# Moving the next rows' statistics one group later, and two transposes ahead, in a state-space mixer kernel

## The chip, the cores and the metric

The kernel runs on one NeuronCore of a Trainium2 chip. The metric is the device time of one launch in microseconds (us), the median over runs; less is better. TensorE is called PE, VectorE DVE, ScalarE ACT, GpSimd POOL and SyncE SP, as in the profile.

## The reference

The input `u` is 4 sequences of 4096 rows of 512 numbers. Each row is normalised, and the normalised rows feed two branches whose outputs are added to `u`:

```
xn   = (u - mean(u)) / sqrt(var(u) + eps)
proj = xn @ W_in.T                    # z, x, B, C, dt, A, trap, angles
a    = g * exp(A * dt) + trap / 2     # one decay per head and row, g = 1 - trap / 2
h    = a * h + x * (g * dt * rot(B))  # scan over the rows, 32 heads of 32 x 64
y    = (h . rot(C) + D * x) * silu(z)
out  = u + y @ W_out.T + ffn(xn)      # ffn: 64 small functions of one projection
```

## The kernel before

The 4096 rows of each sequence are worked through in 32 iterations of 128 rows (`it`), the four sequences (`NB = 4`) side by side. An iteration has a main part and a tail. The main part goes over 8 groups of four heads (`g = 0` to 7, `NG = 8`); each group has two halves (`i = 0, 1`), and the half number is `n = 2 g + i + 1`. The tail sums the outputs of the iteration and makes what the next one needs from its projections.

Every engine has its own program, written out by hand in order, and waits on counting semaphores. `pre` is true in all iterations but the last: it says that there are next rows to prepare. What one group does, in the order of the engines:

- PE: `products` (L1117, 32 small matmuls for a half's score tiles), then `rotate` (L1180) and `project` (L1087, 12 matmuls) for the next group, `to_heads` (L1162), `outputs` (L1136 and L1145), `products` again, `turn_x` (L1152), more `rotate` and `project`, `outputs`, and the feature matmuls (L1237).
- DVE: `scores` (L846, two tiles), `head` (L819: it reads the PSUM bank `dB` that `rotate` wrote, and frees it for the next `rotate`), `update_state` (L869), `combine` (L860 and L863), `hidden` (L879: one unit of the ffn branch, both inputs in SBUF), `head`, `scores`, `scale_x` (L830), `head`, `combine`, `silu` (L837).
- ACT: the exponentials of the score tiles (`exp_diff`, L545), the sigmoid, copies out of PSUM, and `hidden`'s first step.
- POOL: `finish` of the group before (L458, L461, L464), `bar` (L472, the causal mask on a decay tile, which waits for that tile's DMA), and the fading of the state (L487).
- SP: all DMAs, in one queue. In the main part it first issues decay tiles 3 to 6 and `res`, then `load_u` (L331), 1 MB of next rows into `xn`, then the further decay tiles.

The next rows are prepared inside the main part. `statistics(it + 1, entries)` (L781 and L785) reads two of the four sequences' rows of `xn` and waits for the DMA of `load_u` (semaphore `u_in`); it stands between the two `head` calls of groups 1 and 2. ACT's `norm` follows at the end of group 3, DVE's `refine` in group 4, DVE's `norm` (L803) in groups 5 and 6. In group 7 PE transposes the normalised rows in four blocks of 128 columns (`turn_u`, L1192) into the PSUM banks of `xt_bank`; ACT makes each block's high half `x_hi` (`high_half`, L590), DVE the low half `x_lo` (`low_half`, L809). The tail's first `project` needs all four. `feat_bank` says into which bank a group's feature matmuls go.

In the rows below, `xn` is that buffer of rows, `arena` and `ld` hold decay tiles, heads and outputs, `four` is the PSUM tensor with the banks `y0`, `y1`, `dA` and `dB`, and `bank` stands for any of `gp0`, `gp1`, `cA` and `cB`.

Of the kernel before, what the change touches and what calls it, by code (L numbers as in the profile page):

```python
# [32 lines left out]
DM, KD = 512, 4  # L33
# [3 lines left out]
NG = NH // HG  # L37
# [33 lines left out]
def hidden_units(g):  # L71

    return range(HIDDEN_UPTO[g - 1] if g else 0, HIDDEN_UPTO[g])
# [38 lines left out]
def mixer(nc, u, w_in, w_out, w_ffn, pcols, bout, mh_bias, consts, out, n_iter):  # L112
    with ExitStack() as ctx:
# [90 lines left out]
        gp0, gp1, cA, cB = banks  # L204
        four = ctx.enter_context(nc.psum_tensor("four", [P, 4 * TOK], F32))
        y0, y1, dA, dB = (four[:, k * TOK:(k + 1) * TOK] for k in range(4))
        cbank, ybank = (cA, cB), (y0, y1)
        xt_bank = (gp0, gp1, dB, gp0)

        def head_bank(g, q, which):  # L210

# [1 line left out]

        def feat_bank(g):

            return gp1 if g == NG - 1 else gp0

        def rows_of(j, b):

# [521 lines left out]
        def _(dve):  # L741
# [35 lines left out]
            def statistics(n, entries):  # L777

                dve.wait_ge(u_in.sem, u_in.at(n, 1))
                for b in entries:  # L780
                    nc.vector.bn_stats(stats[:, b, :], xn[:, b, :]).then_inc(bn1.sem, 1)  # L781
                for b in entries:
                    dve.wait_ge(bn1.sem, bn1.at(n, b + 1))
                    dve.sem_inc(dve_step, 1)
                    nc.vector.bn_aggr(mv[:, b, :], stats[:, b, :]).then_inc(bn2.sem, 1)  # L785
# [20 lines left out]
            def low_half(n, k):  # L806

                dve.wait_ge(hi_ok.sem, hi_ok.at(n, k + 1))
                nc.vector.tensor_tensor(x_lo[:, k, :], xt_bank[k][:, :], x_hi[:, k, :], ALU.subtract).then_inc(lo_ok.sem, 1)  # L809
# [23 lines left out]
            def silu(it, g):  # L833

                dve.wait_ge(sig_ok.sem, sig_ok.at(it, 3 * g + 3))
                dve.wait_ge(y_ok.sem, y_ok.at(it, g - 1))
                nc.vector.scalar_tensor_tensor(out=gate[:, g % 2, :], in0=gp1[:, :], scalar=ds_col, in1=sig[:, :],  # L837
                                               op0=ALU.mult, op1=ALU.mult).then_inc(gate_ok.sem, 1)

            def scores(it, n):  # L840

                dve.wait_ge(cb_mm.sem, cb_mm.at(it, n))
                dve.wait_ge(exp_ok.sem, exp_ok.at(it, n))
                tiles = decay(n).rearrange("p (q j) (b t) -> p q (j b) t", j=2, b=2)
                for bank, v in ((cA, tiles[:, :, 0::3, :]), (cB, tiles[:, :, 1:3, :])):
                    m = nc.vector.tensor_tensor(v, bank[:, :].rearrange("p (q j t) -> p q j t", q=2, j=2), v, ALU.mult)  # L846
                m.then_inc(s_mul.sem, 1)

            def combine(it, g, i):

                n = 2 * g + i + 1
                half = slice(i * 256, i * 256 + 256)
                dve.wait_ge(y_mm.sem, y_mm.at(it, n))
                dve.wait_ge(e_in[g % 2].sem, e_in[g % 2].at(it, g // 2 + 1))
                if i == 0:
                    dve.wait_ge(ysum_ok.sem, ysum_ok.at(it, g))
                step = 256 + (1 - i) * TOK + i * T
                start = i * TOK + 256
                inter = four[:, start:start + 2 * step].rearrange("p (b c) -> p b c", b=2)[:, :, 0:T]
                nc.vector.tensor_tensor(yc[:, half].rearrange("p (b t) -> p b t", b=2), inter,  # L860
                                        ecum[:, g % 2, half].rearrange("p (b t) -> p b t", b=2), ALU.mult).then_inc(t1_ok.sem, 1)
                dve.wait_ge(t1_ok.sem, t1_ok.at(it, n))
                nc.vector.tensor_tensor(yc[:, half], ybank[i][:, 0:256], yc[:, half], ALU.add).then_inc(yc_ok.sem, 1)  # L863
# [18 lines left out]
            def main(it, pre):  # L882
                for g in range(NG):
                    scores(it, 2 * g + 1)
                    if g == 0:
                        silu(it, 0)
                    if g + 1 < NG:
                        head(it, g + 1, 0, 0)
                        if 1 <= g < 3 and pre:
                            statistics(it + 1, range(2 * g - 2, 2 * g))  # L890
                        if NG - 3 <= g < NG - 1 and pre:
                            b = 2 * (g - NG + 3)
                            norm(it + 1, range(b, b + 2))
                        head(it, g + 1, 0, 1)
                    elif pre:
                        low_half(it + 1, 0)
                    if g:
                        update_state(it, g - 1)
                    combine(it, g, 0)
                    if g + 1 < NG:  # L900
                        for j in hidden_units(g):
                            hidden(it, j)
                        head(it, g + 1, 1, 0)
                    scores(it, 2 * g + 2)
                    if g + 1 < NG:
                        scale_x(it, g + 1)
                        if g == NG - 4 and pre:
                            refine(it + 1)
                        head(it, g + 1, 1, 1)
                    else:  # L910
                        if pre:
                            for k in range(1, KD):
                                low_half(it + 1, k)
                        for j in hidden_units(g):
                            hidden(it, j)
                    combine(it, g, 1)
                    if g + 1 < NG:
                        silu(it, g + 1)
# [161 lines left out]
        def _(pe):  # L1080
# [103 lines left out]
            def turn_u(n, k):  # L1184

                pe.wait_ge(normed.sem, normed.at(n, NB))
                if k == 2:
                    pe.wait_ge(ms_ln.sem, ms_ln.at(n - 1, 1))
                if k == 3:
                    pe.wait_ge(lo_ok.sem, lo_ok.at(n, 1))  # L1190
                for b in range(NB):
                    m = nc.tensor.transpose(xt_bank[k][:, b * T:(b + 1) * T], xn[:, b, k * P:(k + 1) * P], const("ident"))  # L1192
                m.then_inc(xt_mm.sem, 1)

            def main(it, pre):
                n = it + 1
                for g in range(NG):
                    products(it, 2 * g + 1)
                    if g:
                        pe.wait_ge(fs_ok.sem, fs_ok.at(it, g))  # L1200
                    else:
                        pe.wait_ge(xs_ok.sem, xs_ok.at(it, 2))
                    if g + 1 < NG:
                        rotate(it, g + 1, 0, 0)
                        project(gp0, (g + 1) * P).then_inc(x_mm.sem, 1)
                    elif pre:
                        turn_u(n, 0)
                    if g + 1 < NG:
                        rotate(it, g + 1, 0, 1)
                    if g:  # L1210
                        pe.wait_ge(gate_ok.sem, gate_ok.at(it, g + 1))
                        to_heads(it, g - 1)
                    outputs(it, 2 * g + 1)
                    products(it, 2 * g + 2)
                    if g + 1 < NG:
                        turn_x(it, g + 1)
                        rotate(it, g + 1, 1, 0)
                    if g + 1 < NG:
                        pe.wait_ge(gate_ok.sem, gate_ok.at(it, g + 1))
                        pe.wait_ge(state_ok.sem, state_ok.at(it, g))  # L1220
                        project(gp1, DI + (g + 1) * P).then_inc(z_mm.sem, 1)
                        rotate(it, g + 1, 1, 1)
                    elif pre:
                        pe.wait_ge(state_ok.sem, state_ok.at(it, g))
                        for k in range(1, KD):
                            turn_u(n, k)
                    outputs(it, 2 * g + 2)

                    if g + 1 < NG:
                        pe.wait_ge(xs_ok.sem, xs_ok.at(it, 2 * g + 4))  # L1230
                    else:
                        pe.wait_ge(state_ok.sem, state_ok.at(it, g))
                        if pre:
                            pe.wait_ge(lo_ok.sem, lo_ok.at(n, 2))
                    pe.wait_ge(ft_ok.sem, ft_ok.at(it, 1))
                    for b in range(NB):
                        m = mm(feat_bank(g)[0:NF, b * P:(b + 1) * P], feat_t[:, b, :], xs[:, g % 2, 1, b, :], start=True,  # L1237
                               stop=True, skip_group_check=True)
                    m.then_inc(f_mm.sem, 1)
# [162 lines left out]
```

## Time and profile before

| | |
|---|---|
| median of 3 runs | 4549.38 us (4548.07 to 4550.45) |
| the profiled execution | 4551.73 us |
| its span, first to last instruction | 4549.9 us |
| mean granted clock of TensorE | 0.996 of 2.4 GHz |
| PE busy | 4358.6 us, 96% |
| DVE busy | 3853.4 us, 85% |
| ACT busy | 3173.1 us, 70% |
| POOL busy | 1977.1 us, 43% |

The busy share counts matmuls whose ends are modelled and that overlap, so 96% does not say that PE is at its peak. The profiled execution lies 2.35 us above the median of the timed runs.

### The profile page before, as it was taken

How to read it: one execution, taken by the hardware profiler on the slowest of the kernel's cores; microseconds unless marked ns; L12 is line 12 of the kernel's file. 1: busy time of each engine (PE TensorE's matmuls, PEld its weight loads, DVE VectorE, ACT ScalarE, POOL GpSimd, SP SyncE). 2: the span in 40 equal slices, each digit the busy share in tenths (PEclk: the TensorE clock that was granted, in tenths of full speed). 3: DMA queues.
4: the chain of work that ended last, by engine and by line, in shares of the span. 5: the costliest groups of instructions: out<-in, count | busy, mean ns of one | idle time of the engine just before them, and what ended most of it. 6: DMA issues, size and time to landing. Idle time of an engine off the chain costs nothing.

```text
span 4549.9 us, 145875 instructions
## 1 busy us (share of the span) xinstructions
PE 4358.6 (96%) x53952; PEld 2801.6 (62%) x53952; DVE 3853.4 (85%) x6716; ACT 3173.1 (70%) x7560; POOL 1977.1 (43%) x1676
## 2 busy tenths in 40 slices
PE   1899999999999999999999999999999999999999
PEld 0566666666666666666666666666666666666666
DVE  6888888888888888888888888888888888888886
ACT  3677777677776777776777777777767777767775
POOL 3444344444445444444444454443444344444444
PEclk9999999999999999999999999999999999999999
DMA  4333323333223333223333233332233322333322
GB/s 114 96 120 101 101 69 101 123 113 100 84 80 115 120 108 100 70 94 123 119 100 96 74 103 123 109 100 79 87 119 120 104 99 68 101 123 113 100 87 75
DMA packets 364085, 458.32 MB, mean 101 GB/s; under 512 B 15267, under 2 KB 277667, under 8 KB 362915
## 3 DMA queue, kind: packets, MB, share of 16 engines
q1 hardware_dynamic: 363622, 450.86, 30.8%
q8 instruction: 448, 7.34, 0.6%
q14 instruction: 15, 0.12, 0.0%
HBM read 413.05 MB, written 37.75 MB: 99 GB/s over the span
## 4 chain that ended last, share of the span: by engine, by line
PE 64%; DVE 14%; issue 8%; DMA 7%; SPq 4%; ACT 2%; DVEq 1%; ACTq 0%; POOL 0%
PE bank L1087 21%; DMA xn<-in_u_dram 7%; PE bank L1117 6%; PE four L1258 5%; PE four L1251 5%; PE four L1250 5%; PE bank L1237 5%; PE four L1136 3%; PE four L1180 3%; DVE ld L846 2%; DVE arena L830 2%; PE four L1145 2%; PE bank L1162 2%; ACT ld L545 2%; PE bank L1152 2%
## 5 line engine op out<-in xcount | busy, mean ns | idle before, releaser
L545 ACT ACTIVATE ld<-ld,gw 128x128 f32<-128x128 f32 x3072 | 935.8, 389 | 52.3 <-POOL ld L472 50.7
L1087 PE MATMUL bank<-x_hi,w_hi 128*128 128x512 f16 x2304 | 876.9, 381 | 7.8 <-DVE yc L1027 5.3
L1087 PE MATMUL bank<-x_lo,w_hi 128*128 128x512 f16 x2304 | 875.1, 380 | 0.0
L1087 PE MATMUL bank<-x_hi,w_lo 128*128 128x512 f16 x2304 | 875.1, 380 | 0.0
L487 POOL TENSOR_TENSOR state<-state,dec 128x256 f32<-128x256 f32 x256 | 161.7, 632 | 1094.2 <-PE four L1145 1084.7
L472 POOL TENSOR_SCALAR_AFFINE_SELECT ld<-ld 128x1024 f32<-128x1024 f32 x384 | 430.1, 1128 | 446.3 <-DMA ld<-cum_all 446.3
L846 DVE TENSOR_TENSOR ld<-bank,ld 128x512 f32<-128x512 f32 x768 | 492.9, 683 | 109.4 <-PE bank L1117 109.3
L560 ACT ACTIVATE sig<-bank,scales 128x512 f32<-128x512 f32 x256 | 175.9, 687 | 573.1 <-PE bank L1087 572.8
L1117 PE MATMUL bank<-arena 64*64 64x128 f32 x16384 | 565.6, 275 | 3.0
L1117 PEld LDWEIGHTS bank<-arena 64*64 64x64 f32 x16384 | 442.5, 132 | 101.0 <-issue 73.1
L494 POOL TENSOR_TENSOR res<-res,bout_bc 128x512 f32<-128x512 f32 x128 | 174.7, 1365 | 750.7 <-DMA res<-in_u_dram 750.7
L819 DVE SCALAR_TENSOR_TENSOR arena<-four,scales,bshare 128x512 f32<-128x512 f32 x512 | 381.2, 744 | 103.2 <-PE four L1180 101.0
L819 DVE SCALAR_TENSOR_TENSOR arena<-four,scales,cshare 128x512 f32<-128x512 f32 x512 | 381.3, 745 | 93.0 <-PE four L1180 92.9
L1250 PE MATMUL four<-wo_hi,arena_r 128*128 128x512 f32 x1024 | 422.6, 413 | 1.0 <-ACT arena_r L577 1.0
L1180 PE MATMUL four<-trig_h,rot 98*128 98x256 f16 x2048 | 386.0, 274 | 32.8 <-DVE arena L819 26.8
L458 POOL TENSOR_SCALAR arena<-x_t,pc 128x512 f32<-128x512 f32 x256 | 406.8, 1589 | 0.0
L1251 PE MATMUL four<-wo_r,arena_r 128*128 128x512 f32 x1024 | 403.9, 394 | 0.0
L1087 PEld LDWEIGHTS bank<-x_hi,w_lo 128*128 128x128 f16 x2304 | 225.0, 98 | 274.9 <-issue 3.2
L1087 PEld LDWEIGHTS bank<-x_hi,w_hi 128*128 128x128 f16 x2304 | 224.6, 97 | 239.7 <-issue 21.8
L1087 PEld LDWEIGHTS bank<-x_lo,w_hi 128*128 128x128 f16 x2304 | 226.1, 98 | 211.3 <-issue 2.5
L461 POOL TENSOR_TENSOR arena<-arena,yc 128x512 f32<-128x512 f32 x256 | 326.7, 1276 | 67.7 <-DVE yc L863 48.9
L464 POOL TENSOR_TENSOR arena<-arena,gate 128x512 f32<-128x512 f32 x256 | 328.2, 1282 | 21.1 <-issue 1.1
(169 smaller groups left out, 8772.0 us busy)
## 6 DMA issues: line engine op xcount, KB each, us to landing
ld<-cum_all SPq DMA_DIRECT2D x384, 512.0 KB, 4.7
ecum<-ecum_all SPq DMA_DIRECT2D x256, 256.0 KB
arena<-cum_all SPq DMA_DIRECT2D x128, 512.0 KB, 6.7
xn<-in_u_dram SPq DMA_DIRECT2D x32, 1024.0 KB, 10.4
res<-in_u_dram SPq DMA_DIRECT2D x128, 256.0 KB, 5.5
out_dram<-res SPq DMA_DIRECT2D x128, 256.0 KB, 2.1
arena<-in_w_in_dram SPq DMA_DIRECT2D x4, 1216.0 KB, 9.0
wo<-in_w_out_dram SPq DMA_DIRECT2D x1, 2048.0 KB
```

What stands on the lines that cost most here:

```text
L458: nc.gpsimd.tensor_scalar(y[:, g, :], x_t[:, g % 2, :], col("D", g), None, ALU.mult).then_inc(dx_ok.sem, 1)
L461: nc.gpsimd.tensor_tensor(y[:, g, :], y[:, g, :], yc[:, :], ALU.add).then_inc(ysum_ok.sem, 1)
L464: nc.gpsimd.tensor_tensor(y[:, g, :], y[:, g, :], gate[:, g % 2, :], ALU.mult).then_inc(y_ok.sem, 1)
L472: nc.gpsimd.affine_select(out=v, in_=v, compare_op=ALU.is_ge, fill=BARRED, base=0, pattern=[[0, 2 * HG], [1, T]], channel_multiplier=-1).t ...
L545: e = nc.scalar.activation(v, v, ACT.Exp, bias=gw[:, 2 * i + b, h:h + 1])
L819: nc.vector.scalar_tensor_tensor(out=dst[:, g % 2, q, :], in0=bank[:, :], scalar=bias_down, in1=base[:, :], op0=ALU.mult, op1=ALU.add).the ...
L846: m = nc.vector.tensor_tensor(v, bank[:, :].rearrange("p (q j t) -> p q j t", q=2, j=2), v, ALU.mult)
L1087: m = mm(bank[:, :], w[:, k, c0:c0 + P], x[:, k, :], start=(k == 0 and i == 0), stop=(k == KD - 1 and i == 2))
L1117: m = mm(cbank[j ^ b][part:part + T // 2, (2 * q + j) * T:(2 * q + j + 1) * T], bh[r, g % 2, q, tok + part:tok + part + T // 2], ch[r, g % ...
L1180: m = mm(into[:, :, e, :], rot[0:NR, which, 2 * g + q, e:e + 2, :].rearrange("p j n -> p (j n)"), angles[:, :, e, :], start=True, stop=Tru ...
L1250: mm(bank[:, :], y_hi[k][:, tok:tok + T], wo_hi[:, k, :], start=(k == 0), stop=False)
L1251: mm(bank[:, :], y_hi[k][:, tok:tok + T], wo_r[:, k, :], start=False, stop=False)
```

## The change

Three things are done. The two calls of `statistics` move from groups 1 and 2 to groups 2 and 3, with the same entries. In group 7 PE turns blocks 0 and 1 ahead of `to_heads` and `outputs`, where it turned block 0 alone, and blocks 2 and 3 later; for that, block 1 goes into `dB` and block 2 into `gp1`, which swaps the two, and the feature matmuls of group 7 go into `dB`. DVE's low half of block 0 stands behind `update_state` and `combine`, where it stood ahead of them.

```
-        xt_bank = (gp0, gp1, dB, gp0)
+        xt_bank = (gp0, dB, gp1, gp0)
...
-            return gp1 if g == NG - 1 else gp0
+            return dB if g == NG - 1 else gp0
...
-                        if 1 <= g < 3 and pre:
-                            statistics(it + 1, range(2 * g - 2, 2 * g))
+                        if 2 <= g < 4 and pre:
+                            statistics(it + 1, range(2 * g - 4, 2 * g - 2))
...
                         head(it, g + 1, 0, 1)
-                    elif pre:
-                        low_half(it + 1, 0)
                     if g:
                         update_state(it, g - 1)
                     combine(it, g, 0)
+                    if g + 1 == NG and pre:
+                        low_half(it + 1, 0)
...
-                if k == 2:
+                if k == 1:
                     pe.wait_ge(ms_ln.sem, ms_ln.at(n - 1, 1))
...
                     elif pre:
-                        turn_u(n, 0)
+                        for k in range(2):
+                            turn_u(n, k)
...
-                        for k in range(1, KD):
+                        for k in range(2, KD):
                             turn_u(n, k)
```

On DVE, in group 1 of the main part, between the two `head` calls (L819) and up to the `hidden` units, there stood before:

```order
L819 SCALAR_TENSOR_TENSOR arena<-four,scales,bshare 128x512
L779 ISA
L781 BN_STATS stats<-xn 128x6 x2
...
L818 REGISTER_ALU
L819 SCALAR_TENSOR_TENSOR arena<-four,scales,cshare 128x512
L866 REGISTER_ALU
L869 TENSOR_TENSOR state<-bank,state 128x256
L860 TENSOR_TENSOR yc<-four,ecum 128x256
```

and now, at the same place:

```order
L819 SCALAR_TENSOR_TENSOR arena<-four,scales,bshare 128x512
L818 REGISTER_ALU
L819 SCALAR_TENSOR_TENSOR arena<-four,scales,cshare 128x512
L866 REGISTER_ALU
L869 TENSOR_TENSOR state<-bank,state 128x256
L860 TENSOR_TENSOR yc<-four,ecum 128x256
L863 TENSOR_TENSOR yc<-four,yc 128x256
L879 SCALAR_TENSOR_TENSOR acc<-relu,pc,acc 128x256 x2
```

The wait for the rows' DMA and the four instructions behind it are gone from group 1; they stand at the same place of groups 2 and 3.

On PE, in group 7, from the first `products` (L1117) to the second `outputs` (L1136), there stood before:

```order
L1117 MATMUL bank<-arena 64x128 x15
L1192 MATMUL bank<-cst,xn 128x128 [waits normed,fs_ok]
L1192 MATMUL bank<-cst,xn 128x128 x3
L1162 MATMUL bank<-feat,mh 64x2x32 [waits fs_ok,gate_ok]
...
L1136 MATMUL four<-ld,arena 32x128 [waits xs_ok,state_ok,yc_ok,s_mul]
...
L1192 MATMUL bank<-cst,xn 128x128 [waits normed,state_ok]
...
L1192 MATMUL four<-cst,xn 128x128 [waits ms_ln,normed]
...
L1192 MATMUL bank<-cst,xn 128x128 [waits lo_ok,normed]
```

and now:

```order
L1117 MATMUL bank<-arena 64x128 x15
L1192 MATMUL bank<-cst,xn 128x128 [waits normed,fs_ok]
...
L1192 MATMUL four<-cst,xn 128x128 [waits ms_ln,normed]
...
L1162 MATMUL bank<-feat,mh 64x2x32 [waits fs_ok,gate_ok]
...
L1136 MATMUL four<-ld,arena 32x128 [waits xs_ok,state_ok,yc_ok,s_mul]
...
L1192 MATMUL bank<-cst,xn 128x128 [waits normed,state_ok]
...
L1192 MATMUL bank<-cst,xn 128x128 [waits lo_ok,normed]
```

One block more stands ahead of `to_heads` (L1162) and the first `outputs`; one less between the second `products` and the second `outputs`.

On DVE, in group 7, from the first `scores` (L846) on, there stood before:

```order
L846 TENSOR_TENSOR ld<-bank,ld 128x2x256
L809 TENSOR_TENSOR x_lo<-bank,x_hi 128x512 [waits hi_ok]
L869 TENSOR_TENSOR state<-bank,state 128x256 [waits faded,h_mm]
L860 TENSOR_TENSOR yc<-four,ecum 128x256 [waits ysum_ok,e_in1,y_mm]
L863 TENSOR_TENSOR yc<-four,yc 128x256 [waits t1_ok]
L842 REGISTER_ALU
L846 TENSOR_TENSOR ld<-bank,ld 128x2x2x128 [waits exp_ok,cb_mm]
```

and now:

```order
L846 TENSOR_TENSOR ld<-bank,ld 128x2x256
L869 TENSOR_TENSOR state<-bank,state 128x256 [waits faded,h_mm]
L860 TENSOR_TENSOR yc<-four,ecum 128x256 [waits ysum_ok,e_in1,y_mm]
L863 TENSOR_TENSOR yc<-four,yc 128x256 [waits t1_ok]
L809 TENSOR_TENSOR x_lo<-bank,x_hi 128x512 [waits hi_ok]
L842 REGISTER_ALU
L846 TENSOR_TENSOR ld<-bank,ld 128x2x2x128 [waits exp_ok,cb_mm]
```

The low half of block 0 has moved behind `combine`, and still stands ahead of the second `scores`.

## Rows read from the trace of the kernel before

**Rows 1.** The page's chain that ended last, shares of the span by line

```profile
PE bank L1087 21%; DMA xn<-in_u_dram 7%; PE bank L1117 6%; PE four L1258 5%; PE four L1251 5%; PE four L1250 5%; PE bank L1237 5%; PE four L1136 3%; PE four L1180 3%; DVE ld L846 2%; DVE arena L830 2%; PE four L1145 2%; PE bank L1162 2%; ACT ld L545 2%; PE bank L1152 2%
```

**Rows 2.** Waits of the whole run: total us, times, longest us

```profile
DVE stats L781 <- DMA xn<-in_u_dram: 94.0, 32, 6.8
POOL arena L472 <- DMA arena<-cum_all: 122.0, 32, 4.1
```

**Rows 3.** PE timeline, products: start us, us, engine, line, operation

```profile
270.05 1.10 PE L1117 MATMUL bank<-arena 64*64 64x128 f32 x32
...
1930.35 1.10 PE L1117 MATMUL bank<-arena 64*64 64x128 f32 x32
...
1942.19 1.10 PE L1117 MATMUL bank<-arena 64*64 64x128 f32 x32
...
1956.58 1.10 PE L1117 MATMUL bank<-arena 64*64 64x128 f32 x32
...
1968.97 1.10 PE L1117 MATMUL bank<-arena 64*64 64x128 f32 x32
...
2068.65 1.10 PE L1117 MATMUL bank<-arena 64*64 64x128 f32 x32
...
4423.06 1.10 PE L1117 MATMUL bank<-arena 64*64 64x128 f32 x32
```

**Rows 4.** DVE timeline, group 1 of iteration 14; in brackets the idle before

```profile
1943.37 1.29 DVE L846 TENSOR_TENSOR ld<-bank,ld 128x512 f32<-128x512 f32 x2 [0.50 <-PE bank L1117]
...
1948.03 1.29 DVE L781 BATCH_NORM_STATS2 stats<-xn 128x6 f32<-128x512 f32 x2 [2.71 <-DMA xn<-in_u_dram]
```

**Rows 5.** PE timeline, the same group

```profile
1950.38 0.39 PE L1180 MATMUL four<-trig_h,rot 98*128 98x256 f16 x2 [0.76 <-DVE arena L819]
...
1954.34 0.65 PE L1136 MATMUL four<-ld,arena 128*32 128x128 f32 x16 [0.57 <-DVE ld L846]
```

**Rows 6.** DVE timeline, group 2's statistics and then group 3

```profile
1959.63 1.28 DVE L781 BATCH_NORM_STATS2 stats<-xn 128x6 f32<-128x512 f32 x2
...
1973.25 0.75 DVE L819 SCALAR_TENSOR_TENSOR arena<-four,scales,cshare 128x512 f32<-128x512 f32 x1 [1.15 <-PE four L1180]
...
1974.89 0.43 DVE L860 TENSOR_TENSOR yc<-four,ecum 128x256 f32<-128x256 f32 x1 [0.56 <-PE four L1145]
...
1975.69 1.61 DVE L879 SCALAR_TENSOR_TENSOR acc<-relu,pc,acc 128x256 f32<-128x256 f32 x2
```

**Rows 7.** DVE timeline, group 1 of the last iteration, up to group 2

```profile
4436.48 1.29 DVE L846 TENSOR_TENSOR ld<-bank,ld 128x512 f32<-128x512 f32 x2 [0.95 <-PE bank L1117]
...
4442.01 2.18 DVE L879 SCALAR_TENSOR_TENSOR acc<-relu,pc,acc 128x256 f32<-128x256 f32 x2
...
4449.53 0.69 DVE L846 TENSOR_TENSOR arena<-bank,arena 128x512 f32<-128x512 f32 x1 [0.18 <-PE bank L1117]
```

**Rows 8.** POOL timeline, L464 and masks: iteration 14, then the last

```profile
1947.81 1.28 POOL L464 TENSOR_TENSOR arena<-arena,gate 128x512 f32<-128x512 f32 x1
1949.04 1.09 POOL L472 TENSOR_SCALAR_AFFINE_SELECT arena<-arena 128x1024 f32<-128x1024 f32 x1
...
4441.41 1.28 POOL L464 TENSOR_TENSOR arena<-arena,gate 128x512 f32<-128x512 f32 x1 [1.08 <-issue]
```

**Rows 9.** DVE timeline, group 1 of the first iteration

```profile
150.77 0.42 DVE L860 TENSOR_TENSOR yc<-four,ecum 128x256 f32<-128x256 f32 x1 [2.52 <-POOL arena L461]
```

**Rows 10.** DVE timeline, group 7 of iteration 14

```profile
2022.54 0.69 DVE L809 TENSOR_TENSOR x_lo<-bank,x_hi 128x512 f16<-128x512 f32 x1 [1.07 <-ACT x_hi L590]
...
2023.47 0.41 DVE L860 TENSOR_TENSOR yc<-four,ecum 128x256 f32<-128x256 f32 x1
...
2024.26 1.28 DVE L846 TENSOR_TENSOR ld<-bank,ld 128x512 f32<-128x512 f32 x2
```

**Rows 11.** PE timeline, group 7 of iteration 14

```profile
2024.10 0.60 PE L1192 MATMUL four<-cst,xn 128*128 128x128 f32 x4
...
2025.60 0.65 PE L1136 MATMUL four<-ld,arena 128*32 128x128 f32 x16 [0.46 <-DVE ld L846]
```

## The prediction

> **What bounds the kernel now.** I read the chain of work that ended last first. Most of it is PE, with project (L1087) as its largest line, so PE's order is the backbone. One share does not belong there: 7% of the span is the DMA of the next rows into `xn` [rows 1]. A transfer can stand in such a chain only where an engine ran dry for it. The list of waits says where: DVE's statistics waited for that DMA 94.0 us in 32 times [rows 2]. One of the 32 is the first fill ahead of the loop and is the longest at most, 6.8 us, so 31 stalls share at least 87 us, 2.8 us each.
>
> A wait of DVE costs what PE loses by it, so next comes the PE timeline at the starts of `products` [rows 3]. Iteration 14 starts at 1930.35 and the next at 2068.65, 138.30 us apart. Its group 1 runs from 1942.19 to 1956.58, 14.39 us; its group 2 from there to 1968.97, 12.39 us. The two groups have the same work on PE. From the start of iteration 2 (270.05) to that of the last (4423.06) there are 30 periods, 138.43 us each. I take it that the surplus over iteration 14 lies in group 1, whose length hangs on a DMA; then group 1 is 14.52 us on average, 2.13 us above group 2.
>
> In group 1 DVE idles 2.71 us ahead of the statistics [rows 4]. Of this PE sees 0.76 us in front of the next `rotate`, whose bank the late `head` had not freed, and 0.57 us in front of `outputs`, whose score tile came late [rows 5]; the rest of the surplus is in project and weight loads around them. So 2.7 us of idle DVE become 2.0 us of late PE.
>
> **The change, part by part.** *The statistics leave group 1.* The stall goes. In iteration 14 the rows land at 1948.03, and the statistics would now be asked for where group 2's are, at 1959.63 less 2 us, some 9 us after the landing [rows 4, 6]. No stall remains, also where the DMA is a few us later. At the most the gain is 2.13 us for each of 30 iterations, 64 us.
>
> *What group 1 is without statistics* can be read in the last iteration, which has no next rows. Its group 1 from `scores` to `scores` is 13.05 us (4436.48 to 4449.53) and not 12.39: an excess of 0.66 us. The pair of `hidden` units there spans 2.18 us [rows 7], against 1.61 us in group 3 [rows 6]. POOL tells why. `hidden` starts 5.53 us after `scores`, and L464 on POOL had started 4.93 us after `scores` [rows 7, 8]; the first unit ends only after it, the second after the mask that follows. In iteration 14 L464 starts 4.44 us after `scores` [rows 4, 8], 0.49 us earlier, and ends at 5.72, still behind 5.53. The pair would then end 0.49 us earlier and the excess be 0.17 us. If L464 ended just ahead of 5.53, the first unit would meet a mask of 1.09 us at its beginning, and the excess would be near 1.05 us (0.17, less the 0.19 by which L464 ends too late, and 1.09 for the mask). POOL's place is set by a mask that waits for its own DMA, 3.81 us on average [rows 2], and this moves from iteration to iteration, so both kinds will occur. Today the late DVE misses POOL's operations and nothing of this shows. Bounds for the mean excess are 0 and 1.05 us; I take 0.5, in the middle, since iteration 14 lies right beside the edge.
>
> The Trainium skill ("SBUF — State Buffer", section "Who interferes with whom") says that a VectorE instruction with two SBUF inputs and a GpSimd instruction that reads SBUF exclude each other for the whole instruction, and that one with a single SBUF input is not concerned. The trace agrees for L879, as the 2.18 us above show. Taken at its word, each `hidden` that meets POOL pays in full; with the last iteration's 0.66 us everywhere the sum below would be 4505 us.
>
> *The statistics come to group 3.* The pair takes 1.28 us and a little for the aggregates [rows 6]; I take 1.55 us. Group 3 has idle DVE at that place: 1.15 us ahead of the second `head` and 0.56 us ahead of `combine`, both waiting for PE [rows 6], together 1.71 us. The 1.55 us fit with 0.16 us to spare, and `combine` starts when it did. Group 2 carries a pair of statistics before and after the change, at 12.39 us. Without that cover the cost would be 1.55 us in each iteration. Bounds: nothing, and 0.3 us for semaphores that I have not counted; I take nothing. What waits for the statistics, ACT's `norm` at the end of group 3, comes about 8 us later.
>
> *The first iteration.* Its group 1 is long for another reason: `combine` waits there for POOL's L461 until 150.77 [rows 9], and would do so without statistics. Gain nothing.
>
> *Group 7 on DVE.* The low half of block 0 leaves a place where DVE idled 1.07 us for ACT, and `combine` now waits for PE's first `outputs` instead. Before, `combine` began at 2023.47 and the second `scores` at 2024.26, 0.79 us later [rows 10]. Now the low half stands between them, 0.69 us by its row [rows 10] and some 0.60 us from its start to the next operation's, an estimate. So if `combine` can begin 0.60 us earlier, the second `scores` stays where it was. PE's first `outputs` would have been ready for a `combine` 0.5 to 0.7 us ahead of 2023.47; one turned block ahead of it takes at most 0.60 us [rows 11], a part of it in time that PE waits anyway. The second `outputs`, which waited 0.46 us for this `scores` [rows 11], follows it. Bounds for the shift: 0.1 us earlier and 0.5 us later; I take nothing, as the two terms are of one size. The low halves 1 to 3 stay behind the second `scores`, and their high halves are ready no later, since block 1 is turned earlier. The bank swap itself moves no work.
>
> *Sum.* 30 times (2.13 - 0.50) is 49 us. Against the profiled execution's 4551.7 us this gives 4502.8; the median of the timed runs lies 2.3 us lower, 4500.5 us, 1.07% less than 4549.4.
>
> **The rivals.** *All of it is gained (4485 us).* POOL's operations lie beside `hidden` in all iterations. For it: group 2 at 12.39 us. Against it: the last iteration and iteration 14. Chance 0.12.
>
> *Most of it is given back in groups 1 and 3 (4516 to 4525 us).* Excess near 1.05 us in nearly every group 1, and up to 0.3 us in group 3: 30 times (2.13 - 1.05) is 32 us, with group 3 it is 24. For it speaks that L464's end is only 0.19 us behind the start of `hidden` in a typical iteration. Chance 0.15; a further 0.06 for 4525 to 4540 us, this together with a later group 7.
>
> *The wait changes its name (4545 to 4552 us).* Behind the 1 MB of rows the decay tiles 7 and 8 stand in the same queue; if a mask or `scores` of groups 2 and 3 waits for them as long as the statistics did, nothing is gained. Against it: the only long mask wait on `arena` is the one ahead of group 1 [rows 2], and group 2 runs at 12.39 us now right after the landing. Chance 0.05.
>
> *Slower, by the loop in group 7 (about 4562 us).* Block 3 goes into the bank of block 0, so PE's last transpose waits for block 0's low half, which is now behind `combine`, which waits for PE's first `outputs`. PE's second `outputs` stands behind that transpose, and all of the tail behind it. I place this low half at about 2024.2, with the transpose over 1.3 us ahead of the second `outputs` at 2025.60 less its own 0.6. From 0.7 us of lateness on it costs, and it decides from 1.6 us a period on. At 2.0 us for 31 iterations it is 62 us lost against 49 gained. Nothing in the rows makes it that late. Chance 0.04.
>
> **How the numbers follow.** The forecast has the remaining 0.58; its own range, excess 0.1 to 0.9 us, is 4488 to 4513 us. The range reaches from the full gain, 4485, to 4522, inside the third case; left out are the upper cases with some 0.17. A difference under 0.2%, 9 us, could hardly be told from none. Faster by more than that: 0.58, 0.12, 0.15 and 0.06, together 0.91; within it 0.05; slower 0.04.
>
> **What the changed kernel's profile would show.** The wait of the statistics for the DMA falls from 94 us to the first one of up to 6.8 us, and the DMA's 7% leaves the chain. Group 1 from `products` to `products` is 12.4 to 13.4 us and differs between iterations; its `hidden` pair spans 1.1 to 2.2 us, longer where POOL's L464 or mask is under way. Groups 2 and 3 stay within 0.1 us. The stretch from group 7 to the next group 0 stays within 0.3 us. The prediction is wrong if group 1 stays above 13.5 us, if group 3 grows by more than 0.3 us, or if PE waits in group 7 ahead of the last transpose for `x_lo`.

## The result and the profile after

| | before | after |
|---|---|---|
| median | 4547.33 us (6 runs, 4543.95 to 4550.45) | 4505.14 us (6 runs, 4502.00 to 4506.81) |
| profiled execution | 4551.73 us | 4505.69 us |
| span | 4549.9 us | 4503.8 us |

The ratio after to before is 0.9907, with a 95% interval of 0.9897 to 0.9917: 0.9% less time. Forecast were 4500.5 us and a range of 4485 to 4522.

The page's chain that ended last, shares of the span by line, of the changed kernel (some lines of code have moved by one):

```profile
PE bank L1087 26%; PE bank L1117 8%; PE four L1259 5%; PE four L1251 5%; PE four L1252 5%; PE four L1136 5%; PE bank L1238 5%; PE four L1180 4%; PE four L1145 3%; PE bank L1162 3%; DVE ld L846 2%; DVE arena L830 2%; PE bank L1152 2%; DVE arena L819 2%; DVE arena L846 2%
```

The DMA of the rows, 7% in [rows 1], is gone from the lines shown, and PE's own lines have taken its place. The waits over the whole run, total us, times, longest us:

```profile
POOL arena L472 <- DMA arena<-cum_all: 119.8, 32, 4.3
...
DVE yc L860 <- POOL arena L461: 7.8, 8, 2.5
PEld bank L1192 <- DVE x_lo L809: 7.8, 30, 0.3
...
DVE stats L781 <- DMA xn<-in_u_dram: 6.7, 1, 6.7
```

Of the 32 waits of the statistics [rows 2] one is left, the first fill. POOL's mask still waits for its own DMA as before. New are seven of the eight waits of `combine` (L860) for POOL's L461, 5.3 us together without the longest: where the mask's DMA is late, POOL is late, and now DVE is there early enough to notice. New is also a wait of PE in group 7: the last turned block (L1192) waits for the low half of block 0 (L809).

The starts of `products` on PE, for iteration 3, whose group 1 is the shortest kind, and iteration 11, whose group 1 is the longest; each pair is the start of group 1 and of group 2:

```profile
421.96 1.10 PE L1117 MATMUL bank<-arena 64*64 64x128 f32 x32
...
434.52 1.10 PE L1117 MATMUL bank<-arena 64*64 64x128 f32 x32
...
1516.81 1.10 PE L1117 MATMUL bank<-arena 64*64 64x128 f32 x32
...
1530.31 1.10 PE L1117 MATMUL bank<-arena 64*64 64x128 f32 x32
```

Group 1 took 12.56 us in the one and 13.50 in the other; it was 14.39 in [rows 3]. Taken over the same 30 iterations of both traces, from the starts of these rows, the groups are:

| us, mean of iterations 2 to 31 | before | after |
|---|---|---|
| group 0 | 11.84 | 11.84 |
| group 1 | 14.53 | 12.96 (12.57 to 13.50) |
| group 2 | 12.39 | 12.39 |
| group 3 | 12.49 | 12.49 |
| groups 4, 5, 6 | 12.55, 12.57, 12.39 | 12.55, 12.58, 12.39 |
| group 7 to the next group 0 | 49.66 | 49.59 |
| period | 138.43 | 136.79 |

Two expectations below have 12.52 and 12.61 us for groups 4 and 5 after the change; from the starts of `products` they are 12.55 and 12.58. 30 times 1.64 us is 49.3 us. The part of the program ahead of iteration 2 was 3.5 us longer in this execution (iteration 2 began at 273.50 and not at 270.05), which leaves the 46 us by which the two profiled executions differ.

DVE and POOL in group 1 of iteration 11, where group 1 was long:

```profile
1517.99 1.29 DVE L846 TENSOR_TENSOR ld<-bank,ld 128x512 f32<-128x512 f32 x2 [0.50 <-PE bank L1117]
...
1522.73 0.43 DVE L860 TENSOR_TENSOR yc<-four,ecum 128x256 f32<-128x256 f32 x1 [0.56 <-PE four L1145]
...
1523.53 2.64 DVE L879 SCALAR_TENSOR_TENSOR acc<-relu,pc,acc 128x256 f32<-128x256 f32 x2
```

```profile
1522.33 1.29 POOL L464 TENSOR_TENSOR arena<-arena,gate 128x512 f32<-128x512 f32 x1
1523.56 1.10 POOL L472 TENSOR_SCALAR_AFFINE_SELECT arena<-arena 128x1024 f32<-128x1024 f32 x1
1524.60 1.28 POOL L472 TENSOR_SCALAR_AFFINE_SELECT ld<-ld 128x1024 f32<-128x1024 f32 x1
```

and in iteration 3, where it was short:

```profile
423.14 1.29 DVE L846 TENSOR_TENSOR ld<-bank,ld 128x512 f32<-128x512 f32 x2 [0.50 <-PE bank L1117]
...
428.67 1.70 DVE L879 SCALAR_TENSOR_TENSOR acc<-relu,pc,acc 128x256 f32<-128x256 f32 x2
```

```profile
427.51 1.28 POOL L464 TENSOR_TENSOR arena<-arena,gate 128x512 f32<-128x512 f32 x1
428.73 1.36 POOL L472 TENSOR_SCALAR_AFFINE_SELECT arena<-arena 128x1024 f32<-128x1024 f32 x1
```

In both the two `hidden` units (L879) come 5.54 us after `scores` (L846). A unit that POOL holds ends 0.28 us after POOL's operation. In iteration 11 the first unit is held by the first mask (it ends 0.28 us behind the mask's end at 1524.66), the second by the next mask: the pair spans 2.64 us. In iteration 3 the first unit gets in ahead of the first mask, and only the second is held: 1.70 us. In both rows the mask begins just behind the first unit, 0.03 us in iteration 11 and 0.06 in iteration 3, and the rows of L464 and the mask overlap by some 0.05 us, so the rows alone don't say to the last hundredth who came first. POOL was 0.03 us further on in the one than in the other (L464 at 4.34 and 4.37 us after `scores`), so 0.03 us of POOL decide over 0.94 us of DVE. The end of the pair explains the group. Over the 30 iterations the length of group 1 is 12.39 us plus the time by which the pair ends later than 7.04 us after `scores`, with a correlation of 0.9999: the pair ends 8.18 us after it in iteration 11 and 7.23 in iteration 3. The kernel before obeys the same line in 29 of the 30 iterations (the other, iteration 27, is 0.8 us longer still): its pair in iteration 14 ended 9.05 us after `scores` and its group took 2.00 us over 12.39 [rows 3, 4].

Group 7 of iteration 14 after the change, on DVE and then on PE:

```profile
2004.76 1.29 DVE L846 TENSOR_TENSOR ld<-bank,ld 128x512 f32<-128x512 f32 x2 [0.50 <-PE bank L1117]
2006.37 0.42 DVE L869 TENSOR_TENSOR state<-bank,state 128x256 f32<-128x256 f32 x1 [0.32 <-PE bank L1162]
2007.37 0.42 DVE L860 TENSOR_TENSOR yc<-four,ecum 128x256 f32<-128x256 f32 x1 [0.58 <-PE four L1145]
...
2008.17 0.68 DVE L809 TENSOR_TENSOR x_lo<-bank,x_hi 128x512 f16<-128x512 f32 x1
2008.77 1.28 DVE L846 TENSOR_TENSOR ld<-bank,ld 128x512 f32<-128x512 f32 x2
```

```profile
2008.23 1.33 PE L1192 MATMUL bank<-cst,xn 128*128 128x128 f32 x8
2010.10 0.65 PE L1136 MATMUL four<-ld,arena 128*32 128x128 f32 x16 [0.54 <-DVE ld L846]
```

DVE's 1.07 us of waiting for ACT [rows 10] have become 0.32 and 0.58 us of waiting for PE. From the first to the second `scores` it takes 4.01 us; it was 4.09 (2020.17 to 2024.26 in the trace before). That is the 0.07 us of the table.

The row of 8 matmuls is two blocks, and they do not follow each other without a break: the last block begins at 2008.91, 0.30 us after the matmul before it, where 0.11 us is usual, and 0.06 us after the low half of block 0 has ended (2008.85). So PE does wait there for `x_lo`, some 0.2 us, in every one of the 31 iterations that have next rows. It costs nothing, as the block is over 0.54 us before PE goes on, which waits for `scores`.

### The profile page after: what moved, and what is told of

Its sections match the earlier page's. It is cut to its first block, busy times and chain, and to the rows that moved or that the text cites. A ratio compares the mean times of both kernels' runs of the same rounds, so it can differ in the third digit from the quotient of the medians.

```text
span 4503.8 us, 145875 instructions
## 1 busy us (share of the span) xinstructions
PE 4352.6 (97%) x53952; PEld 2804.7 (62%) x53952; DVE 3883.9 (86%) x6716; ACT 3175.8 (71%) x7560; POOL 1991.2 (44%) x1676
## 4 chain that ended last, share of the span: by engine, by line
PE 77%; DVE 14%; issue 5%; ACT 1%; DMA 1%; SPq 1%; DVEq 0%; POOL 0%; ACTq 0%; POOLq 0%
PE bank L1087 26%; PE bank L1117 8%; PE four L1259 5%; PE four L1251 5%; PE four L1252 5%; PE four L1136 5%; PE bank L1238 5%; PE four L1180 4%; PE four L1145 3%; PE bank L1162 3%; DVE ld L846 2%; DVE arena L830 2%; PE bank L1152 2%; DVE arena L819 2%; DVE arena L846 2%
## 5 line engine op out<-in xcount | busy, mean ns | idle before, releaser
L846 DVE TENSOR_TENSOR ld<-bank,ld 128x512 f32<-128x512 f32 x768 | 492.4, 682 | 109.5 <-PE bank L1117 109.4
L1117 PE MATMUL bank<-arena 64*64 64x128 f32 x16384 | 565.2, 275 | 2.7
L1117 PEld LDWEIGHTS bank<-arena 64*64 64x64 f32 x16384 | 442.4, 132 | 100.6 <-issue 72.8
L819 DVE SCALAR_TENSOR_TENSOR arena<-four,scales,bshare 128x512 f32<-128x512 f32 x512 | 380.6, 743 | 105.2 <-PE four L1180 103.2
L819 DVE SCALAR_TENSOR_TENSOR arena<-four,scales,cshare 128x512 f32<-128x512 f32 x512 | 380.6, 743 | 93.0 <-PE four L1180 93.0
L458 POOL TENSOR_SCALAR arena<-x_t,pc 128x512 f32<-128x512 f32 x256 | 407.0, 1590 | 0.0
L461 POOL TENSOR_TENSOR arena<-arena,yc 128x512 f32<-128x512 f32 x256 | 326.8, 1277 | 67.7 <-DVE yc L863 48.9
L464 POOL TENSOR_TENSOR arena<-arena,gate 128x512 f32<-128x512 f32 x256 | 328.3, 1282 | 21.2 <-issue 1.2
## 6 DMA issues: line engine op xcount, KB each, us to landing
xn<-in_u_dram SPq DMA_DIRECT2D x32, 1024.0 KB, 10.4
```

Of the source, the lines that this page charges most:

```text
L458: nc.gpsimd.tensor_scalar(y[:, g, :], x_t[:, g % 2, :], col("D", g), None, ALU.mult).then_inc(dx_ok.sem, 1)
L461: nc.gpsimd.tensor_tensor(y[:, g, :], y[:, g, :], yc[:, :], ALU.add).then_inc(ysum_ok.sem, 1)
L464: nc.gpsimd.tensor_tensor(y[:, g, :], y[:, g, :], gate[:, g % 2, :], ALU.mult).then_inc(y_ok.sem, 1)
L819: nc.vector.scalar_tensor_tensor(out=dst[:, g % 2, q, :], in0=bank[:, :], scalar=bias_down, in1=base[:, :], op0=ALU.mult, op1=ALU.add).the ...
L1117: m = mm(cbank[j ^ b][part:part + T // 2, (2 * q + j) * T:(2 * q + j + 1) * T], bh[r, g % 2, q, tok + part:tok + part + T // 2], ch[r, g % ...
```

## The experiments

Each was timed beside runs of the kernel before on the same chip; the ratio to them is given, with the length of the groups from its trace.

**The two parts apart.** The statistics alone, on the kernel before:

```
-                        if 1 <= g < 3 and pre:
-                            statistics(it + 1, range(2 * g - 2, 2 * g))
+                        if 2 <= g < 4 and pre:
+                            statistics(it + 1, range(2 * g - 4, 2 * g - 2))
```

> The kernel before with one part of the change: the statistics in groups 2 and 3, group 7 as it was. If the whole gain comes from the stall of group 1, group 1 is about 12.96 us on average as in the changed kernel, group 7 to the next group 0 stays at 49.66 us, and the time is 4505 us plus 31 times 0.08, about 4507.6. If the two parts need each other (the rival), it is 4515 us or more.

Measured: 4505.17 us, ratio 0.9897 (0.9881 to 0.9914); group 1 13.07 us, group 7 to the next 49.67. And all the rest of the change without it (the banks, `turn_u` and `low_half` as in the diff, the statistics in groups 1 and 2):

```
-                        if 2 <= g < 4 and pre:
-                            statistics(it + 1, range(2 * g - 4, 2 * g - 2))
+                        if 1 <= g < 3 and pre:
+                            statistics(it + 1, range(2 * g - 2, 2 * g))
```

> The kernel before with the other part: two blocks turned ahead and the first low half behind combine in group 7, the statistics still in groups 1 and 2. If the parts are independent, the stretch from group 7 to the next group 0 is 49.58 us as in the changed kernel and the time is 2 to 3 us under that of before. A rival in which group 7 carries a real part of the gain would make it 10 us or more shorter.

Measured: 4548.54 us, ratio 0.9995 (0.9986 to 1.0005); group 1 14.47 us, group 7 to the next 49.59. The gain is the statistics' alone. Group 7 gives its 0.07 to 0.08 us in the trace, too little for the timed runs.

**What the cover in group 3 is worth.** On the changed kernel, all four statistics in group 3:

```
-                        if 2 <= g < 4 and pre:
-                            statistics(it + 1, range(2 * g - 4, 2 * g - 2))
+                        if g == 3 and pre:
+                            statistics(it + 1, range(NB))
```

> The changed kernel with all four statistics in group 3, none in group 2. Cover theory: group 3 has 1.71 us of idle DVE at that place; four statistics with their aggregates take 3.1 us, so combine is 1.4 us late; the hidden unit then comes behind POOL's masks and takes 0.48 and not 1.03 us, which gives half of it back. Group 3 becomes 13.1 us (from 12.49), the time 4505 plus 31 times 0.6, about 4524 us. If DVE's idle time in a group is worth nothing to PE (the rival), the time stays at 4505; if it is paid in full, without what the masks give back, it is 4543.

Measured: 4511.11 us, ratio 0.9913 (0.9897 to 0.9930); group 3 12.77 us, group 1 12.88. DVE in group 3 of iteration 3:

```profile
445.66 1.29 DVE L846 TENSOR_TENSOR ld<-bank,ld 128x512 f32<-128x512 f32 x2 [0.48 <-PE bank L1117]
...
447.52 2.46 DVE L781 BATCH_NORM_STATS2 stats<-xn 128x6 f32<-128x512 f32 x4
...
451.23 0.41 DVE L860 TENSOR_TENSOR yc<-four,ecum 128x256 f32<-128x256 f32 x1
...
452.02 1.06 DVE L879 SCALAR_TENSOR_TENSOR acc<-relu,pc,acc 128x256 f32<-128x256 f32 x2
```

`combine` comes 5.57 us after `scores`, where 4.73 us is its place with idle DVE ahead of it (1970.16 to 1974.89 in the trace before). It is 0.84 us late and not 1.4. Four statistics with their aggregates hold DVE for 2.72 us (447.52 to the next `head` at 450.24) and not for the 3.1 reckoned; a pair takes 1.53 (1959.63 to 1961.16 in the trace before), so four cost less than twice a pair. And 1.9 us of them were covered, a little more than the 1.71 of idle DVE. The pair of `hidden` units is free of the masks, as expected, 1.06 us. It ends 7.42 us after `scores`, 0.38 over 7.04, and the group is 0.38 us over 12.39. So the idle time is a cover that runs out, and one pair fits under it; the size that I gave was too large (group 3 at 13.1).

**Is the excess a meeting with POOL, or a full DVE?** On the changed kernel, group 1's units stand later on DVE, the same work:

```
                     if g + 1 < NG:
-                        for j in hidden_units(g):
-                            hidden(it, j)
+                        if g != 1:
+                            for j in hidden_units(g):
+                                hidden(it, j)
                         head(it, g + 1, 1, 0)
...
                         silu(it, g + 1)
+                    if g == 1:
+                        for j in hidden_units(g):
+                            hidden(it, j)
```

> The changed kernel with group 1's two hidden units on DVE behind silu, at the end of the group, instead of behind combine; the same work on DVE, at a time at which POOL is not in L464 or a mask. Contention theory: the excess of group 1 (0.57 us on average, up to 1.1) goes, the units take 0.48 us each, group 1 is 12.39 to 12.5 us in every iteration, and the time is about 4505 minus 30 times 0.5, 4488 to 4491 us. If group 1 is long because DVE has too much work in it (the rival), nothing changes: 4505 us within 3.

Measured: 4482.38 us, ratio 0.9848 (0.9832 to 0.9865). Group 1 is 12.39 us in every one of the 30 iterations. DVE at the end of group 1 of iteration 15 (`scores` is still L846 here, `products` is L1121):

```profile
2051.82 1.29 DVE L846 TENSOR_TENSOR ld<-bank,ld 128x512 f32<-128x512 f32 x2 [0.50 <-PE bank L1121]
...
2063.63 1.06 DVE L879 SCALAR_TENSOR_TENSOR acc<-relu,pc,acc 128x256 f32<-128x256 f32 x2
```

```profile
2062.90 1.56 POOL L458 TENSOR_SCALAR arena<-x_t,pc 128x512 f32<-128x512 f32 x1
```

The units run 11.81 us after `scores`, unheld, though POOL is at work there too: L458, with one tensor as input, does not hold them. This alone does not settle the cause, since they also left the chain from `combine` to the second `scores`, on which PE waits. The next two leave DVE's order alone and change POOL's. Group 1's masks behind the fading of the state:

```
-                    for n in range(2 * g + 4 if g else 3, 2 * g + 6):
-                        if n <= 2 * NG:
-                            bar(it, n)
+                    masks = [n for n in range(2 * g + 4 if g else 3, 2 * g + 6) if n <= 2 * NG]
+                    if g != 1:
+                        for n in masks:
+                            bar(it, n)
...
                     nc.gpsimd.tensor_tensor(s, s, d, ALU.mult).then_inc(faded.sem, 1)
+                    if g == 1:
+                        for n in masks:
+                            bar(it, n)
```

> The changed kernel with one move on POOL and none on DVE: group 1's two masks stand behind the fading of the state instead of ahead of it. Contention theory: the first hidden unit of group 1 can meet L464 only, the second nothing, so group 1 is 12.39 to 12.5 us; but POOL is then late in group 2, where L464 ends and the masks begin at the hidden units' time, and group 2 gets an excess of 0.5 to 1.1 us. In sum about 4505 less 17 plus 15 to 33: 4503 to 4521 us. If POOL's place has nothing to do with it (the rival), groups 1 and 2 keep 12.96 and 12.39 us.

Measured: 4498.31 us, ratio 0.9887 (0.9871 to 0.9904); group 1 12.45 us, group 2 12.93, group 3 12.39. DVE (`hidden` is L883 here) in groups 1 and 2 of iteration 4:

```profile
560.81 1.19 DVE L883 SCALAR_TENSOR_TENSOR acc<-relu,pc,acc 128x256 f32<-128x256 f32 x2
...
573.35 1.92 DVE L883 SCALAR_TENSOR_TENSOR acc<-relu,pc,acc 128x256 f32<-128x256 f32 x2
```

and POOL in group 2 of the same iteration:

```profile
571.44 1.29 POOL L464 TENSOR_TENSOR arena<-arena,gate 128x512 f32<-128x512 f32 x1
572.66 2.33 POOL L472 TENSOR_SCALAR_AFFINE_SELECT ld<-ld 128x1024 f32<-128x1024 f32 x2
```

With DVE's order untouched the excess has moved from group 1 to group 2, where the masks (572.66 to 574.99) now lie under the units (from 573.35). That is the meeting with POOL, shown from POOL's side. And with the condition `g != 1` replaced by "only for `g == 0`" and the masks behind the fading in all groups from 1 on:

> The changed kernel with the masks behind the fading in all groups from 1 on; DVE's order is untouched. Contention theory: no mask is under way when the hidden units come, neither in group 1 nor in 2, L464 at the most: groups 1 and 2 are within 0.15 us of 12.39, group 3 too where the offset does not push L464 onto the units; about 4488 us, 4495 where groups 3 and 5 pay for the later POOL. A rival cost, masks too late for ACT's exponentials, would show as longer groups everywhere.

Measured: 4485.07 us, ratio 0.9858 (0.9842 to 0.9874); groups 1 to 3 12.40, 12.39 and 12.51 us, group 5 12.40, group 7 to the next 49.76. Group 1's units meet the end of L464 at the most:

```profile
559.10 1.06 DVE L883 SCALAR_TENSOR_TENSOR acc<-relu,pc,acc 128x256 f32<-128x256 f32 x2
```

The 0.17 us at the end are the price of a late mask 16 in the last group: it pushes POOL's L461, for which `combine` of group 7 now waits 0.76 us and starts 0.18 us later than in the changed kernel (3.98 and 3.80 us after `products` in iteration 4).

**Was it the wait, or where the statistics stand?** On the kernel before, the rows' DMA ahead of the `res` loads in SP's queue:

```
+                if pre:
+                    load_u(it + 1)
                 for b in range(2):
...
                     sp.dma_start(res[:, b, :], u_chunk[it - 1, :, b, :]).then_inc(res_in[b].sem, 16)
-                if pre:
-                    load_u(it + 1)
```

> The kernel before with one move on SP: the rows' DMA is issued ahead of the two res loads instead of behind them; the statistics stay in groups 1 and 2. If it is the wait for the DMA that costs, and not where the statistics stand, the rows land about 3.5 us sooner (3.1 us of SP's issue of the res loads, and their 0.5 MB), the stall of 2.8 us on average is gone, the statistics of 1.5 us fit into 1.9 us of idle DVE as in groups 2 and 3, and group 1 is 12.8 to 13.1 us: about 4508 us. If the DMA engines are the limit, so that the rows land no sooner (the rival), 4549.

Measured: 4536.36 us, ratio 0.9980 (0.9970 to 0.9989); group 1 14.00 us. The wait of the statistics, total us, times, longest us:

```profile
DVE stats L781 <- DMA xn<-in_u_dram: 50.4, 32, 7.6
```

and DVE in group 1 of iteration 4:

```profile
559.59 1.29 DVE L781 BATCH_NORM_STATS2 stats<-xn 128x6 f32<-128x512 f32 x2 [1.62 <-DMA xn<-in_u_dram]
...
562.92 1.98 DVE L879 SCALAR_TENSOR_TENSOR acc<-relu,pc,acc 128x256 f32<-128x256 f32 x2
```

I had expected the stall to go. It was halved, from 2.8 to 1.4 us on average: the DMA was issued only 2.5 us sooner and not 3.5 (7.1 us ahead of group 1 and not 4.6, medians), and the transfer itself took 11.4 us to land (median) where it had taken 10.4. Of the halved stall only 0.5 us per iteration reached PE, because the units now came early enough to meet POOL's masks, 1.98 us in the row. Less wait did give less time, with the statistics where they were; how much of group 1 could be had by an earlier DMA alone stays open.

The other test of the same chain, on the kernel before, with the same edit as above for late units in group 1:

> The kernel before, its statistics and their stall in groups 1 and 2, with group 1's hidden units behind silu. If DVE's chain behind the stall is what PE waits for, the 0.98 us of the two units leave that chain: group 1 falls from 14.5 to about 13.5 us and the time from 4549 to about 4520 us. If late hidden units help only by missing POOL, which they miss here anyway (the rival), the time stays at 4549.

Measured: 4519.84 us, ratio 0.9939 (0.9922 to 0.9955); group 1 13.53 us, the statistics' wait still 90.6 us in all. Behind the stall everything on DVE up to the second `scores` and `scale_x` counts for PE in full, so that 0.98 us of moved work gave 1.00 us.

**Group 7's parts.** On the changed kernel, the low half of block 0 in its old place (as the lines with a minus in the diff have it), the turning as changed:

> The changed kernel with block 0's low half back ahead of update_state and combine in group 7; two blocks are still turned ahead. If the 0.08 us that the stretch from group 7 gained come from the low half's new place, they go, and the turned block ahead of the outputs shows as a cost: 49.66 us or a little more, 4507 to 4512 us. If they come from the turning, the stretch stays at 49.58 us and the time at 4505.

Measured: 4507.16 us, ratio 0.9912 (0.9896 to 0.9929); group 7 to the next 49.67 us. The 0.08 us come from the low half's place, and the earlier turned block costs nothing there. The timed runs can't resolve it.

**Further down.** Late units in groups 1 and 3 (the condition `g in (1, 3)` in the edit above):

> The changed kernel with the hidden units of groups 1 and 3 behind silu. Contention theory: group 3 loses its excess of 0.10 us too (a unit of 1.03 us becomes 0.48), so it is 12.39 us, and the time is that of the run with group 1 alone, 4482 us, less 3, about 4479. If group 3's 0.10 us have another cause (the rival), 4482.

Measured: 4480.84 us, ratio 0.9855 (0.9838 to 0.9871); group 3 12.39 us. Late units in groups 1, 3, 4 and 5:

> The changed kernel with the hidden units of groups 1, 3, 4 and 5 behind silu. Groups 4 and 5 are 12.52 and 12.61 us with units of 0.48 to 0.57 us; if what is left there over 12.39 is also DVE's chain up to scale_x (with refine and norm in it), the later units take it away: 31 times 0.35 us on top of groups 1 and 3, about 4470 us. If DVE's whole work in a group is the limit there (the rival), the lateness moves to the next scores and the time stays at 4481.

Measured: 4494.05 us, ratio 0.9878 (0.9862 to 0.9895); group 4 12.39 us, but group 5 13.12. DVE at the first `scores` of group 5 in iteration 4, behind the late units of group 4:

```profile
608.15 1.28 DVE L846 TENSOR_TENSOR arena<-bank,arena 128x512 f32<-128x512 f32 x2
...
610.01 2.45 DVE L803 TENSOR_SCALAR xn<-xn,mv,nt 128x512 f32<-128x512 f32 x2
```

Here `scores` comes straight behind the late units, without idle time ahead of it, 2.57 us after PE began `products` (605.58), where 1.18 us is usual (1516.81 to 1517.99 above), and 2.45 us of `norm` follow. So it is group 4 that has no room at its end, and the rival was right there: the units' lateness is handed on to group 5, which has `norm` to carry. Group 5's own late units cost group 6 nothing, 12.39 us. Last, late units in groups 1 and 3 together with group 5's masks behind the fading (`g != 5` and `g == 5` in POOL's edit):

> The changed kernel with the hidden units of groups 1 and 3 behind silu and, on POOL, group 5's two masks behind the fading of the state. With all masks late group 5 was 12.43 us instead of 12.61; if this comes from group 5's own masks, which there meet norm and the hidden units on DVE, it is had without the 0.17 us that mask 16 cost in the last group: 31 times 0.18 less than with the late units alone, about 4475 us. If POOL's lateness only moves the meeting into group 6 (the rival, as it did from group 1 to 2), group 6 grows and the time stays at 4481 or above.

Measured: 4477.94 us, ratio 0.9842 (0.9829 to 0.9856); group 5 12.48 us, group 6 12.39. It had half of the gain in group 5 that I expected (0.10 of 0.18 us). Its median is the lowest here, 1.6% under the kernel before and 0.6% under the changed one, but its interval overlaps those of late units in group 1 and in groups 1 and 3, so the timed runs do not tell these three apart.

## Why the prediction was right, point by point

- *The stall of 2.7 us at the DMA bounds group 1, and PE sees 2.13 us of it.* Right: 14.53 against 12.39 us, and with the statistics elsewhere the wait is gone in all 31 iterations. The change of group 7 alone left it, and the time, as they were.
- *No stall comes back in group 2.* Right: the one wait that is left, 6.7 us, is the first fill.
- *The excess of group 1, 0 to 1.05 us, 0.5 taken.* Right: 0.57 on average, 0.18 to 1.11. Its cause was given as POOL's operations under the `hidden` units, and that moving POOL's masks moves the excess shows it. I had put iteration 14's POOL beside the edge; the edge is as sharp as that, 0.03 us of POOL for 0.94 us. The pair spans 1.70 to 2.64 us, where 1.1 to 2.2 was forecast, since the second unit meets a mask in every iteration. That the 0.5 was so near is in part luck: it was the middle of wide bounds. Iteration 14, for which I had read 0.17 us, came out at 0.85, because its L464 started 4.09 us after `scores` and not 4.44; and with the same order in group 1 the mean excess was 0.49 to 0.69 us in the traces of three other runs (both pairs in group 3, the statistics alone, the early low half). What I missed is small: where POOL is latest, `combine` waits for L461 as well.
- The Trainium skill ("SBUF — State Buffer", section "Who interferes with whom") has the exclusion between a VectorE instruction with two SBUF inputs and a GpSimd instruction that reads SBUF. The runs agree for L879 against L464 and the masks. They differ for L458, which reads SBUF as well: in all 14 traces a unit that began under it took 0.47 to 0.86 us, with up to 1.46 us of L458 left. Here the measurement decides: L458 does not hold a unit. That section states its rule on a single SBUF input only for instructions outside the two-port performance modes. The statistics, with one SBUF input, were not lengthened beside POOL either: 1.28 us per pair before and after.
- *The pair of statistics in group 3 costs nothing.* Right, 12.49 us before and after. The bound of the cover was right in kind; with twice the work it ran out, though by 0.84 us where the expectation had 1.4.
- *Group 7: nothing, within 0.1 us earlier and 0.5 later.* Right: 0.07 us earlier. But one of the signs of being wrong came true: PE does wait in group 7 ahead of the last transpose for `x_lo`, 7.8 us in 30 waits by the weight loads' row above, where no such wait stood before. The chain of the rival *Slower, by the loop in group 7* is there, then, in every iteration. Why it costs nothing is that its slack held: the last transpose was over 0.54 us ahead of the second `outputs`, where I had reckoned some 0.7.
- *The sum.* 49 us were forecast for the loop, 49.3 measured in it. Two small misses cancel there: the excess was 0.07 us larger than the 0.5 taken, and group 7 gave 0.07 us where nothing was taken. The timed medians differ by 42 us, since the kernel before ran at 4547.3 over six runs where 4549.4 stood at first, and the changed kernel's six lie at 4505.1. The 4.6 us by which the forecast was low lie outside the loop and are not explained in full: the start of iteration 2 alone ranges from 267.7 to 274.3 us over the 14 traces, and it was at 270.05 and 273.50 in the two that were compared.
- *The rivals.* The full gain of 64 us was not to be had by this change, but it was there: with late units group 1 is at 12.39 us. The wait did not pass to the decay tiles: POOL's waits for them on `arena` were 119.8 us after and 122.0 before, and group 2 stayed at 12.39 us.

## What to carry to other kernels

A wait for a DMA in the middle of a helper engine's order can be cured by asking for the data one round later, as long as the new place has idle time of its own; look there for how much. When a stall goes, compare a round that never had it (here the last iteration): what the stall had kept apart now meets, and that round shows the new price beforehand. Where an operation of one engine holds one of another, their relative place decides; here moving either one, the `hidden` units or POOL's masks, gave back what the stall's removal had left. What else depends on the moved work has to be looked at each time: late units in group 4 cost more in group 5 than they gave.

## What the runs showed that I had not expected

A move of 0.03 us in POOL's place decides over 0.94 us of DVE (iterations 3 and 11 above): a unit that gets in ahead of the mask runs unheld, and one that just misses waits for all of the mask. POOL pays too, if less: a mask that a unit has got in ahead of takes 1.27 to 1.36 us in group 1, where 1.09 is usual. So a late transfer of one decay tile, which sets POOL's place, reaches PE by way of two engines that no semaphore connects at that point. And the same `hidden` units cost PE 0.57 us in one place of the group and nothing in another, though DVE is 86% busy over the span.
